# Layer norm of the first pass computed in rows of pixels instead of rows of channels

### What is the reference?

```python
mu = x.mean(-1, keepdims=True)
var = ((x - mu) ** 2).mean(-1, keepdims=True)
x_norm = (x - mu) / jnp.sqrt(var + EPS) * gamma + beta
x_gray = x_norm.mean(-1)
grad_h = jnp.abs(x_gray[:, :, 1:] - x_gray[:, :, :-1]).mean(axis=(1, 2))
grad_v = jnp.abs(x_gray[:, 1:, :] - x_gray[:, :-1, :]).mean(axis=(1, 2))
...                                  # four scores, a small MLP, argmax
x_sel = jnp.where(is_v, jnp.swapaxes(x_norm, 1, 2), x_norm)
t = x_sel.reshape(b, h * w, c) @ fc1_w + fc1_b
...                                  # depthwise convolution of 3 along the sequence
t = jax.nn.gelu(t, approximate=False)
return x + (t @ fc2_w + fc2_b).reshape(b, h, w, c)
```

### What does the change do?

The mean, the centring, the square, the variance and the normalisation are now done with 112 pixels on the partitions and 28 pixels of 96 channels in the row, on VectorE and GpSimd. The reciprocal root is taken of 112 x 28 values. Both the centred pixels (with the mean as a 97th channel) and the normalised ones are turned by transposes, and copied by ScalarE to XM and XN. The two turnings share banks 0 and 1. The grey row is a matmul of the normalised block with one column of weights; four blocks write to partitions 0, 32, 64 and 96 of bank 2, and it goes out in 14 transfers instead of two. Two of the seven blends of an image move to the next image's time. The image buffer is loaded in another order of pixels (four consecutive pixels per partition and block).

```diff
-    MEAN_AT, VAR_AT, LOGS_AT, NORMED_AT = {1: 0, 2: 1, 6: 2, 7: 3}, {3: 0, 4: 1, 8: 2, 9: 3}, {4: (0, 1), 9: (2, 3)}, {5: (0, 1), 10: (2, 3)}
-    TURN_AT = {11: (0, 1), 12: (2, 3), 13: (4, 5, 6)}
+    STATS_AT, VARIANCE_AT = {0: 0, 1: 1, 2: 2, 3: 3}, {1: 0, 2: 1, 3: 2, 4: 3}
+    LOGS, NORMED_AT, GREY_AT, GREY_OUT = 5, {6: (0, 1), 7: (2,), 8: (3,)}, {11: 0, 12: 1}, 13
+    TURN_AT = {1: (0, 1), 2: (2, 3), 3: (4, 5), 4: (6,)}
+    TURN_NORMED_AT = {7: (0, 1), 8: (2, 3), 9: (4, 5), 10: (6,)}
     DIFFS, SUMS, SCORE, SEL1, SEL2, EXPO, FLAG = 2, 3, 5, 6, 7, 8, 9
-    BLEND_AT = {9: (0,), 10: (1, 2), 11: (3,), 12: (4,), 13: (5, 6)}
-    CONV_BANKS, FC2_BANK, SEL_BANK = (4, 5, 6), 7, 3
+    BLEND_AT, BLEND_NEXT_AT = {9: 0, 10: 1, 11: 2, 12: 3, 13: 4}, {5: 5, 6: 6}
+    CONV_BANKS, FC2_BANK, SEL_BANK, GREY_BANK = (4, 5, 6), 7, 3, 2
...
-        XTr = x.rearrange("b h w c -> b (h w) c").rearrange("b (p j) c -> b p j c", j=TP)
+        XTr = x.rearrange("b h w c -> b (h w) c").rearrange("b (m p j) c -> b p m (j c)", m=NB, j=JB)
         blocks_of = lambda g: 2 if 2 * g + 1 < NB else 1
...
+        tokens_of = lambda g: slice(2 * g * JB, (2 * g + blocks_of(g)) * JB)
+        raster = lambda t: t.rearrange("c (p j) -> c j p", j=JB)
+        GREY_DMAS = 2 * NB
...
+                def step(i, k, norm, sel, late, unit):
+                    if norm and k == GREY_OUT:
+                        sp.wait_ge(s["grey_out"], 2 * i + 2)
+                        if i >= 1:
+                            sp.wait_ge(s["diffs"], 2 * i)
+                        for m in range(NB):
+                            line = 32 * (m % 4)
+                            rows = GR[line:line + 1, m // 4, :].rearrange("o (h w) -> o h w", w=W)
+                            sp.dma_start(GH[m * RB:(m + 1) * RB, :], rows).then_inc(s["grey_tiles"], 16)
+                            skip = 1 if m == 0 else 0
+                            sp.dma_start(GN[m * RB - 1 + skip:(m + 1) * RB - 1, :], rows[:, skip:, :]).then_inc(s["grey_tiles"], 16)
                     if due(unit) is not None:
                         store(due(unit))
...
+                    if k == LOGS and i + 1 < B:
+                        sp.wait_ge(s["xc"], (i + 1) * NGR)
+                        load(i + 1)
...
                 def turn_block(n, m):
...
+                    pe.wait_ge(s["xc"], n * NGR + (m // 2 + 1))
+                    if m >= 2:
+                        pe.wait_ge(s["xm"], n * NB + (m - 1))
+                    elif n >= 1:
+                        pe.wait_ge(s["xn"], n * NB)
+                    for j in range(JB):
+                        mm = pe.transpose(PS[0:C + 1, m % 2, j * 112:(j + 1) * 112], XC[:, JB * m + j, :], ident[0:112, 0:112])
                     mm.then_inc(s["turned"], 1)
...
+                def turn_normed(n, m):
+                    pe.wait_ge(s["xnt"], n * NGR + (m // 2 + 1))
+                    if m >= 2:
+                        pe.wait_ge(s["xn"], n * NB + (m - 1))
+                    else:
+                        pe.wait_ge(s["xm"], n * NB + NB)
+                    for j in range(JB):
+                        mm = pe.transpose(PS[0:C, m % 2, j * 112:(j + 1) * 112], SQ[:, JB * m + j, :], ident[0:112, 0:112])
+                    mm.then_inc(s["turned_normed"], 1)
+                def grey(n, half):
+                    pe.wait_ge(s["xn"], n * NB + min(4 * half + 4, NB))
+                    if n >= 1 or half:
+                        pe.wait_ge(s["grey_out"], 2 * n + half)
+                    for m in range(4 * half, min(4 * half + 4, NB)):
+                        line = 32 * (m % 4)
+                        mm = pe.matmul(PS[line:line + 1, GREY_BANK, 0:TB], gw[:], XN[:, n % 2, m * TB:(m + 1) * TB], start=True, stop=True)
+                    mm.then_inc(s["grey"], 1)
...
-                Xv = X[:].rearrange("c (p j) -> c j p", j=TP)
                 def copy_turned(n, m):
                     act.wait_ge(s["turned"], n * NB + (m + 1))
...
+                    if n >= 3:
+                        act.wait_ge(s["out"], 2 * ((n - 3) * NB + m + 1))
+                    act.copy(raster(XM[:, n % 3, m * TB:(m + 1) * TB]), PS[0:C + 1, m % 2, 0:TB].rearrange("c (j p) -> c j p", j=JB)).then_inc(s["xm"], 1)
+                def copy_normed(n, m):
+                    act.wait_ge(s["turned_normed"], n * NB + (m + 1))
+                    if n >= 2:
+                        act.wait_ge(s["xs"], (n - 1) * NB)
+                    act.copy(raster(XN[:, n % 2, m * TB:(m + 1) * TB]), PS[0:C, m % 2, 0:TB].rearrange("c (j p) -> c j p", j=JB)).then_inc(s["xn"], 1)
+                def logs(i):
+                    act.wait_ge(s["token_var"], (i + 1) * NGR)
+                    if i >= 1:
+                        act.wait_ge(s["xnt"], i * NGR)
+                    act.activation(TR[:], TV[:], ACT.Ln, scale=1.0 / C, bias=eps[:, 0:1]).then_inc(s["lv"], 1)
+                    act.wait_ge(s["lv"], i + 1)
+                    act.activation(TR[:], TR[:], ACT.Exp, scale=-0.5).then_inc(s["rstd"], 1)
...
+                def stats(i, g):
+                    rows = tokens_of(g)
+                    n = rows.stop - rows.start
+                    if g == 0:
+                        dve.wait_ge(s["img_loaded"], i * 16 + 16)
+                    dve.tensor_reduce(TM[:, rows], XT[:, rows, :], AX.X, ALU.add).then_inc(s["token_sum"], 1)
+                    dve.wait_ge(s["token_sum"], i * NGR + (g + 1))
+                    if i >= 1:
+                        dve.wait_ge(s["turned"], i * NB)
+                        dve.wait_ge(s["xnt"], (i - 1) * NGR + (g + 1))
+                    dve.tensor_scalar(XC[:, rows, C:C + 1], TM[:, rows].unsqueeze(2), 1.0 / C, None, ALU.mult).then_inc(s["token_mean"], 1)
+                    dve.wait_ge(s["token_mean"], i * NGR + (g + 1))
+                    dve.tensor_tensor(XC[:, rows, 0:C], XT[:, rows, :], XC[:, rows, C:C + 1].broadcast_to([112, n, C]), ALU.subtract).then_inc(s["xc"], 1)
+                def variance(i, g):
+                    rows = tokens_of(g)
+                    dve.wait_ge(s["sq"], i * NGR + (g + 1))
+                    if i >= 1:
+                        dve.wait_ge(s["lv"], i)
+                    dve.tensor_reduce(TV[:, rows], SQ[:, rows, :], AX.X, ALU.add).then_inc(s["token_var"], 1)
+                def grey_rows(i, half):
+                    dve.wait_ge(s["grey"], 2 * i + (half + 1))
+                    if i >= 1:
+                        dve.wait_ge(s["grey_tiles"], i * 16 * GREY_DMAS)
+                    dve.tensor_copy(GR[:, half, :], PS[0:C + 1, GREY_BANK, 0:TB]).then_inc(s["grey_out"], 1)
...
                 def square(i, g):
...
+                    rows = tokens_of(g)
+                    pool.wait_ge(s["xc"], i * NGR + (g + 1))
+                    if i >= 1:
+                        pool.wait_ge(s["turned_normed"], i * NB)
+                    pool.tensor_tensor(SQ[:, rows, :], XC[:, rows, 0:C], XC[:, rows, 0:C], ALU.mult).then_inc(s["sq"], 1)
+                def normed(i, g):
+                    rows = tokens_of(g)
+                    pool.wait_ge(s["rstd"], i + 1)
+                    pool.tensor_tensor(SQ[:, rows, :], XC[:, rows, 0:C], TR[:, rows].unsqueeze(2).broadcast_to([112, rows.stop - rows.start, C]),
+                                       ALU.mult).then_inc(s["xnt"], 1)
...
+                def step(i, k, norm, sel, late, unit):
+                    if norm and k in STATS_AT:
+                        square(i, STATS_AT[k])
+                    if norm:
+                        for g in NORMED_AT.get(k, ()):
+                            normed(i, g)
+                    if sel and k in BLEND_AT:
+                        split(i - 1, BLEND_AT[k])
+                    if late and k in BLEND_NEXT_AT:
+                        split(i - 2, BLEND_NEXT_AT[k])
```

More of the change, by code:

```diff
@@ L206, in scan_pass @@
     BLOCKS = B * NB
-    GY = C + 2
+    JB = TP // NB
     BEHIND = 4
-    MEAN_AT, VAR_AT, LOGS_AT, NORMED_AT = {1: 0, 2: 1, 6: 2, 7: 3}, {3: 0, 4: 1, 8: 2, 9: 3}, {4: (0, 1), 9: (2, 3)}, {5: (0, 1), 10: (2, 3)}
-    TURN_AT = {11: (0, 1), 12: (2, 3), 13: (4, 5, 6)}
+    STATS_AT, VARIANCE_AT = {0: 0, 1: 1, 2: 2, 3: 3}, {1: 0, 2: 1, 3: 2, 4: 3}
+    LOGS, NORMED_AT, GREY_AT, GREY_OUT = 5, {6: (0, 1), 7: (2,), 8: (3,)}, {11: 0, 12: 1}, 13
+    TURN_AT = {1: (0, 1), 2: (2, 3), 3: (4, 5), 4: (6,)}
+    TURN_NORMED_AT = {7: (0, 1), 8: (2, 3), 9: (4, 5), 10: (6,)}
     DIFFS, SUMS, SCORE, SEL1, SEL2, EXPO, FLAG = 2, 3, 5, 6, 7, 8, 9
-    BLEND_AT = {9: (0,), 10: (1, 2), 11: (3,), 12: (4,), 13: (5, 6)}
-    CONV_BANKS, FC2_BANK, SEL_BANK = (4, 5, 6), 7, 3
+    BLEND_AT, BLEND_NEXT_AT = {9: 0, 10: 1, 11: 2, 12: 3, 13: 4}, {5: 5, 6: 6}
+    CONV_BANKS, FC2_BANK, SEL_BANK, GREY_BANK = (4, 5, 6), 7, 3, 2
     with ExitStack() as ctx:
@@ L219, in scan_pass @@
         gcol = sb("gcol", [C, 1]); becol = sb("becol", [C, 1]); fc2row = sb("fc2row", [1, C + 1]); fc2b = sb("fc2b", [C + 1, 1])
-        gmean = sb("gmean", [C, 1])
```

(117 more changed lines are left out.)

1 line of the change is left out of this document (removed).

### Where does the old version spend its time?

One profiled execution on the slowest core, in us unless ns is written; L12 is line 12 of the kernel. 1 busy time (PEld: TensorE's weight loads), 2 busy tenths in 40 slices (PEclk: granted clock), 3 DMA queues, 4 the chain that ended last, 5 costly groups with the idle time before them and its releaser, 6 DMA issues. The chain is left out here.

```text
span 11220.5 us, 391982 instructions
## 1 busy us (share of the span) xinstructions
PE 10679.5 (95%) x158292; PEld 8402.3 (75%) x158292; DVE 7580.4 (68%) x13453; ACT 7550.8 (67%) x12917; POOL 5850.2 (52%) x7492
## 2 busy tenths in 40 slices
PE   6999998999999999998989999998999999999999
PEld 3666666777777777777767777776888888888887
DVE  4555555777777777774467676766777777777776
ACT  4555554777777777774357676765777777777777
POOL 2333333777777777771034444443555555555555
PEclk9999998999999999999989999998999999999999
DMA  2111111222222222225633333332111111111110
GB/s 61 51 46 49 48 43 34 52 52 52 52 52 52 52 52 52 52 53 163 216 88 79 76 80 77 79 77 55 26 26 26 26 26 25 26 26 26 26 26 23
DMA packets 1105563, 617.40 MB, mean 55 GB/s; under 512 B 864635, under 2 KB 1076550, under 8 KB 1099688
## 3 DMA queue, kind: packets, MB, share of 16 engines
q1 hardware_dynamic: 1091368, 552.46, 20.7%
q10 hardware_dynamic: 12288, 38.54, 1.0%
HBM read 307.18 MB, written 282.75 MB: 53 GB/s over the span
## 5 line engine op out<-in xcount | busy, mean ns | idle before, releaser
L1508 POOL TENSOR_TENSOR L_HdL<-L_Hd,L_HdH 128x392 fp32r<-128x392 f32 x1536 | 1578.1, 1027 | 280.9 <-POOL L_HdH L1506 230.0
L1002 PE MATMUL banks<-L_ident,L_PR 113*113 113x113 f32 x9216 | 1204.9, 267 | 1.5 <-ACT L_PR L1247 0.8
L1002 PEld LDWEIGHTS banks<-L_ident,L_PR 113*113 113x113 f32 x9216 | 1146.0, 181 | 66.0 <-DVE L_X L1412 9.7
L1231 ACT COPY L_PT<-banks 113x452 f32<-113x452 f32 x1792 | 886.0, 538 | 397.6 <-PE banks L1002 395.4
L1247 ACT ACTIVATE L_PR<-L_SX 113x588 f32<-113x588 f32 x1536 | 1087.9, 708 | 84.6 <-DVE L_SX L1369 10.1
L1065 PE MATMUL banks<-L_VB,L_PT 113*49 113x34 f32 x36864 | 1074.3, 213 | 2.0 <-ACT L_PT L1231 1.0
L1065 PEld LDWEIGHTS banks<-L_VB,L_PT 113*49 113x49 f32 x36864 | 1006.2, 126 | 63.5 <-issue 1.6
L1363 DVE TENSOR_REDUCE L_MX<-banks 113x12 f32<-113x588 f32 x1024 | 782.7, 764 | 360.9 <-PE banks L1048 360.9
L1497 POOL CAST L_XNH<-L_XN 97x392 fp32r<-97x392 f32 x512 | 448.3, 876 | 1098.9 <-DVE L_XN L1425 1098.9
L1506 POOL CAST L_HdH<-L_Hd 128x392 fp32r<-128x392 f32 x1536 | 784.0, 510 | 329.9 <-issue 305.3
L1556 POOL COPY L_XN<-L_XR 96x392 f32<-96x392 f32 x256 | 151.8, 593 | 1290.7 <-DMA L_XR<-L_norm 1207.1
(11 more groups left out here) (247 smaller groups left out, 28650.8 us busy)
## 6 DMA issues: line engine op xcount, KB each, us to landing
L_X<-after_L SPq DMA_DIRECT2D x768, 147.0 KB
after_L<-L_X SPq DMA_DIRECT2D x512, 147.0 KB
conv_T<-L_norm_by_phase SPq DMA_DIRECT2D x96, 512.0 KB, 3.3
L_norm_by_phase<-L_XP SPq DMA_DIRECT2D x512, 84.0 KB, 2.1
scan_XT<-in_x SPq DMA_DIRECT2D x32, 1176.0 KB, 7.1
L_norm<-L_XA SPq DMA_DIRECT2D x256, 147.0 KB, 1.9
L_conv<-conv_D ACTq DMA_DIRECT2D x96, 392.0 KB, 3.0
L_XR<-L_norm SPq DMA_DIRECT2D x256, 147.0 KB, 2.4
```

What stands on the lines that cost most here:

```text
L1002: mm = pe.transpose(bank(TURN[a])[0:SPAN, (k % 4) * SPAN:(k % 4 + 1) * SPAN], PR[:, st.v if lag else st.u, 2 * k:2 * k + 2, :].rearrange(" ...
L1231: act.copy(PT[:, st.v if lag else st.u, 4 * a:4 * a + 4, :].rearrange("c k q -> c (k q)"), bank(TURN[a])[0:SPAN, 0:4 * SPAN]).then_inc(s[f ...
L1508: pool.tensor_tensor(HdL[:, u, j].bitcast(F32R), Hd[:, u, j], HdH[:, u, j], ALU.subtract).then_inc(s[f"hd_parts_{j}"], 1)
```

### How long did it take before?

| | before |
|---|---|
| median of 3 runs | 11228.43 us (11223.51 to 11228.84) |
| the profiled execution | 11222.26 us, span 11220.5 us |
| granted TensorE clock, mean | 0.977 |
| first pass, by the trace | from 65.67 us (first image load issued) to about 1765 us |
| grey row of one image sent (L343) | at 805.44 us, of the next at 856.59 us: 51.15 us an image |
| PE, DVE, ACT, POOL busy in 1500 to 1550 us | 49.62, 27.71, 28.23, 19.80 us |

### What did the forecast say?

TensorE was taken to bound the first pass: minus 5.5 us an image, 2.5 us back, so minus 3 us for each of 30 images, and about 10 us less at the start: 11,125 us, range 11,045 to 11,210.

### What happened to the run time?

About level: a run takes 0.34% less time than it did.

| | before | after |
|---|---|---|
| median | 11224.39 us (7 runs, 11215.46 to 11228.84) | 11181.06 us (7 runs) |
| ratio | | 0.9966, 95% interval 0.9955 to 0.9977 |
| the profiled execution, span | 11220.5 us | 11178.3 us |
| one image in steady state, by the start of ScalarE's absolute values (L491 before, L488 after), mean of 28 and 29 distances | 51.29 us | 49.96 us |

The change makes the kernel 43 us faster. Six of the seven runs lie between 11177.50 and 11195.81 us; one took 21893.65 us and is left out of the ratio.

What follows compares the result with a forecast made beforehand.

Steps and rivals of the forecast that it cites:

- minus 5.5 us an image: TensorE, per image: 14 matmuls removed save 10.5 us; 28 transposes add 2.7 us, seven grey matmuls 2 to 2.5 us.
- The grey matmuls overlap, 2 to 2.5 us: TensorE: seven one-column matmuls in different column groups overlap, 2 to 2.5 us; one behind the other they cost 5.3 us.
- ScalarE waits for the grey differences behind VectorE's new reductions: Third slot: differences stand behind VectorE's new reductions, so ScalarE's copy of the third block comes 1 to 2 us late.
- About 1 us more is lost behind the exponential of the selection: ScalarE, after the selection's exponential: the copies of turned blocks are about 1 us late again.
- 2.5 us come back: TensorE, per image: waits for ScalarE's copies through two shared banks return 2.5 us, leaving minus 3 us for 30 images.
- The 14 grey transfers: Third slot: the prediction put the grey differences behind new reductions on VectorE, and gave no size for the transfers.
- VectorE gains 3 us, GpSimd 4 us of work, neither sets the pace: Per image: VectorE gains some 3 us and GpSimd some 4 us of work, inside a 46 us period.
- About 10 us less at the start: Start of the kernel: about 10 us less, besides minus 3 us for each of 30 images.
- The other side: Strongest slower case: grey matmuls don't overlap, two-bank waits 4 us; 1.3 us more an image, 11,265 us; slower 0.11.

### Why was the prediction right and where it was wrong?

It forecast 11,125 us, 100 us less than before, and the kernel took 11,181, 43 us less. The direction is right and the time is inside the range of 11,045 to 11,210, but the gain is less than half of what was forecast. The main cause of the outcome: the change takes 5.2 us of TensorE's path for each image, and 3.9 us of it come back, because in the fourth slot TensorE waits for ScalarE's copies and then, in about three images of five, runs at half clock for a while. With the turning of the centred pixels given four banks instead of two, and only the waits that guard them changed, the kernel took 11,055.8 us.

- *TensorE bounds the first pass; 14 matmuls go, 28 transposes and seven grey matmuls come, minus 5.5 us an image.* Right. With the wait removed by four banks an image took 46.06 us where it took 51.29 before the change: minus 5.2 us. TensorE's busy time an image fell from 51.0 to 45.2 us, minus 5.8 us, and its idle time rose from 0.3 to 0.9 us.
- *The grey matmuls overlap, 2 to 2.5 us.* Right in kind, and they are cheaper: 1.7 us for the seven. With all of them written to one partition of one column group, on top of the four banks, they took 5.4 us, and the kernel 11,178.5 us, 123 us more. The Trainium skill, "TensorE: Matmul & The Clock Gate", section "Part 3: Packing small matmuls — row/col tiling", says that matmuls whose outputs start at different multiples of 32 partitions run at once, with a gain of 2.38 times for three column tiles. The trace agrees that they run at once, and its gain is larger: 2.34 us against 0.86 us is 2.7 times for three, 3.10 against 0.86 is 3.6 times for four.
- *ScalarE waits for the grey differences behind VectorE's new reductions, so the third block's copy is late and TensorE, with two banks, waits 1 to 2 us.* The mechanism is right, in each link. ScalarE's absolute values of the differences moved behind its copies gave 11,058.5 us, the four banks 11,055.8 us, and VectorE's differences ahead of its reductions (with two grey transfers instead of 14) 11,064.0 us. The size was too small: with four banks TensorE's idle time over 29 images was 24.9 us where the changed kernel had 94.3, so the wait costs 2.4 us an image.
- *About 1 us more is lost behind the exponential of the selection.* Wrong: that wait of the transposes of normalised pixels is 0.2 us (3.2 us in 20 images). Another one of 0.6 us wasn't foreseen, before the selection's second small matmul (12.5 us in 20 images). Four banks leave both where they are, so they are part of the 46.06 us.
- *2.5 us come back.* This is the step that failed: the term was mis-sized. 4.4 us came back: the 3.9 us above and 0.5 us of other new waits. The idle time of TensorE is 3.2 us an image after (2.4 + 0.6 + 0.2) and was 0.3 us before, so 2.9 us of it are new; and the term left out the clock. TensorE's granted clock was 1.00 in the whole steady stretch before; after, it fell to 1.2 GHz at the waits of the fourth slot in about three images of five, for 75 us in all. Over 29 images TensorE was busy for 1354.6 us with these waits and for 1310.8 us on the same matmuls without them: 1.5 us more an image. At half speed the 75 us cost up to 37 us, which is 1.2 us of it; the other 0.3 us is not explained. With the wait gone, by either edit, the clock was 1.00 again. So 2.4 + 1.5 = 3.9 us an image are the distance between the changed kernel's 49.96 us and the 46.06 us. From the first image's absolute values to the last one's, 118.9 us lie between these two kernels, of 125 us between their times.
- *The 14 grey transfers.* The prediction named VectorE's order and not the transfers as what makes the differences late. Right: with two transfers the kernel took 11,173.9 us, 7 us less, an interval that overlaps that of the changed kernel; with the differences ahead of the reductions as well, it took 11,064.0 us.
- *VectorE gains 3 us, GpSimd 4 us of work, neither sets the pace.* Right for the work: 28.7 to 32.3 us and 19.2 to 23.0 us an image. But VectorE's order did set the pace in one slot, which busy times can't show.
- *About 10 us less at the start.* Roughly right in size: ScalarE's absolute values come 7.0, 9.9 and 6.3 us earlier for the first three images (111.30 instead of 118.33 us, 147.73 instead of 157.59, 199.24 instead of 205.55). The granted clock differs there as well, which the forecast didn't name: from 60 to 150 us it was 0.73 on average before and 0.99 after. How much of the gain comes from it, no run shows.
- *The other side: grey matmuls that don't overlap (2.8 us more) and waits of 4 us instead of 2.5 give 11,265 us.* What came back was 4.4 us, so the waits with their clock came at that size; the grey matmuls did overlap.

### What carries over to other kernels?

When work leaves the engine that bounds the kernel, ask of each wait that used to be harmless on the other engines what now stands behind it: ScalarE waited for the grey differences for 5.57 us before and 4.68 us after, and only after did copies stand behind it that TensorE needed two blocks later. Such a wait is cured by the order on the waiting engine or by deeper buffers: 123 us and 125 us here. Taking 12 of the 14 grey transfers away gave 7 us, which the noise doesn't clearly separate from nothing. A gap of 2 to 3 us on a TensorE that was always busy must be priced with the clock that may fall behind it: here the same matmuls took 1.5 us an image longer, up to 1.2 us of it by the low clock, on top of 2.4 us of gap.

### What did the runs show of the hardware?

The clock fell at short idle spells of a TensorE that was busy otherwise. Ahead of the fifth block's transposes the changed kernel has 30 spells of 1.85 to 3.88 us, and 19 of them have a low stretch that begins inside the spell or at most 2.2 us behind it: 15 of the 17 spells of 2.38 us and more, and 4 of the 13 of 2.24 us and less. So a longer spell more often has a low stretch, but its length alone doesn't decide: the one of 2.38 us that ended at 898.56 us has a low stretch from 900.01 us, and the one of 1.86 us that ended at 849.48 us has none, but the one of 1.86 us that ended at 249.78 us has one from 251.48 us, and the one of 2.39 us that ended at 201.31 us has none.

Small operations of VectorE grew when GpSimd was at work. The first subtraction of the differences took 198 ns on average before and 552 ns after: at 895.50 us it took 0.83 us and ended 0.06 us behind GpSimd's square (894.80 + 1.47 = 896.27). In 400 to 1400 us, 12 of the 20 took 0.39 to 0.83 us, each ending 0.06 to 0.07 us behind a square; the other eight took 0.21 us, with no square beside them or only its last 0.1 us. The scaling of 112 x 8 means (L539) takes 0.17 to 0.18 us in 40 cases and 0.81 to 0.97 us in the 20 that run beside a square, 415 ns on average. The Trainium skill, "SBUF — State Buffer", section "Who interferes with whom", says that a VectorE instruction with two SBUF inputs contends with a GpSimd instruction that reads SBUF. The trace agrees for the subtraction. That the 0.6 us (0.83 instead of 0.21 us) lengthened TensorE's wait is likely from the order of the rows, but no run took GpSimd's squares away.
